# Filling score operands by copies inside SBUF, and computing a bound ahead of the remaining splits

### Which function is being tuned?

```python
STRIDE, LOCAL, D = 4, 8, 8
x = x + 0.5 * ffn(layernorm(x))              # 128 -> 512 -> gelu -> 128
h = layernorm(x)
q, k, v = (heads(h @ w) for w in (q_w, k_w, v_w))      # 16 heads of 8
q = q * sigmoid(unity_scale)
scores = einsum('bhqd,bhkd->bhqk', q, k) / sqrt(D)
scores = where((j % STRIDE == 0) | (abs(i - j) <= LOCAL), scores, -inf)
x = x + einsum('bhqk,bhkd->bhqd', softmax(scores), v) @ o_w + o_b
x = x + 0.5 * ffn(layernorm(x))
```

### What does the change do?

Each part of a block's strided keys now goes from the parts straight into its rows of `KS`, nine copies a block; the queries of block 0 go the same way into `QS`. The parts of the last block have a buffer of their own. VectorE splits the strided keys of blocks 2 and 3 first, then computes the bound and the flag, and only then makes the other splits of both blocks; the wait of ScalarE's sixth exponential is for the last of these. SyncE's order follows. On the untaken path of the flag, the queries of block 0 are written to DRAM from `QS`.

```diff
@@ the buffers of the parts
-        QKP = [PRO[:, o:o + 3 * QB].bitcast(BF16).rearrange("p (i s) -> p i s", i=PARTS) for o in (0, 3 * QB)]
+        LASTP = sb("last_parts", [P, 3 * QB])
+        QKP = [t[:, o:o + 3 * QB].bitcast(BF16).rearrange("p (i s) -> p i s", i=PARTS) for t, o in ((PRO, 0), (PRO, 3 * QB), (PRO, 0), (LASTP, 0))]
...
+        last_splits = [(NB - 2, 0), (NB - 1, 0), (NB - 2, 1), (NB - 2, 2), (NB - 1, 1), (NB - 1, 2)]
+
+        def split_seen(b, part):
+            return 4 * b + 4 if b < NB - 2 else 4 * (NB - 2) + 4 * last_splits.index((b, part)) + 4
@@ SyncE
-            def write_strided(b):
-                sp.wait_ge(split, 4 * b + 4)
+            def load_strided(b):
+                sp.wait_ge(split, split_seen(b, 0))
                 for i in range(PARTS):
-                    sp.dma_start(ks_st[b, i].rearrange("j p k -> p j k"), QKP[b % 2][:, :, SOF:LOF]).then_inc(ks_out[b], 16)
+                    for j in range(PARTS):
+                        r = (i * PARTS + j) * D
+                        sp.dma_start(KS[r:r + D, b, :, :], QKP[b][:, j, SOF:LOF]).then_inc(ld_ks[b], 16)
+
+            def load_q_first():
+                sp.wait_ge(split, 4)
+                for i in range(PARTS):
+                    for j in range(PARTS):
+                        r = (i * PARTS + j) * D
+                        sp.dma_start(QS[r:r + D, :, :, :].rearrange("d g h s -> d (g h) s"),
+                                     QKP[0][:, i, 0:QB]).then_inc(ld_q0, 16)
...
-            def load_strided(b):
-                sp.wait_ge(ks_out[b], 16 * PARTS)
-                sp.dma_start(KS[0:PROD, b, :, :].rearrange("r h k -> r (h k)"),
-                             ks_st[b].rearrange("i j (d h) k -> (i j d) (h k)", h=NH)).then_inc(ld_ks[b], 16)
...
-            write_strided(0)
-            write_q(0)
+            load_strided(0)
+            load_q_first()
             write_local(0)
             for g in range(NG):
                 load_max(0, g, ld_q[g])
                 load_ones(0, g)
-            load_strided(0)
-            write_strided(1)
+            load_strided(1)
             write_local(1)
-            sp.wait_ge(q_out[0], 16 * PARTS)
-            for g in range(NG):
-                load_q(0, g, ld_q[g])
-            load_strided(1)
             for c in range(2):
                 sp.wait_ge(kl_out[c], 16)
-            for g in range(NG // 2):
+            for g in range(NG):
                 load_k(0, g, ld_q[g])
-            write_q(1)
-            write_strided(2)
-            write_strided(NB - 1)
             load_strided(2)
             load_strided(NB - 1)
-            for g in range(NG // 2, NG):
-                load_k(0, g, ld_q[g])
+            write_q(1)
             write_local(2)
             write_q(2)
             write_local(NB - 1)
@@ ScalarE, first unit, sixth exponential
-                                act.wait_ge(split, 4 * NB + 8)
+                                act.wait_ge(split, split_seen(NB - 1, 2))
@@ VectorE
             def split_block(b):
 
                 dve.wait_ge(qk_ready, 3 * b + 3)
-                if b >= 2:
-                    dve.wait_ge(ks_out[b - 2], 16 * PARTS)
-                    dve.wait_ge(kl_out[b - 2], 16)
-                    dve.wait_ge(q_out[b - 2], 16 * PARTS)
                 split_cols(b, slice(0, 2 * QB), 4 * b)
 
-            def split_last(part):
...
+            def split_part(b, part):
+
+                if (b, part) == last_splits[0]:
+                    dve.wait_ge(ld_ks[0], 16 * PARTS * PARTS)
+                    dve.wait_ge(ld_q0, 16 * PARTS * PARTS)
+                    dve.wait_ge(kl_out[0], 16)
                 dve.wait_ge(qk_ready, 3 * b + 1 + part)
...
+                if b == NB - 1:
+                    split_part(NB - 2, 0)
                 if b >= 2:
                     norms(b - 2)
-                if b:
+                if b and b < NB - 1:
                     split_block(b - 1)
-            split_last(0)
             norms(NB - 2)
-            split_last(1)
+            split_part(NB - 1, 0)
             norms(NB - 1)
...
-            split_last(2)
+            for b, part in last_splits[2:]:
+                split_part(b, part)
             dve.wait_ge(flag_set, 1)
```

More of the change, by code:

```diff
@@ L72, in program @@
         q_st = nc.dram_tensor("q_parts", [NB, PARTS, PARTS, P, QB], BF16, kind="Internal").ap()
-        ks_st = nc.dram_tensor("k_strided_parts", [NCH, PARTS, PARTS, P, P], BF16, kind="Internal").ap()
         kl_st = nc.dram_tensor("k_local_parts", [PARTS, P, LK], BF16, kind="Internal").ap()
@@ L196, in program @@
         split = sem("split")
-        ks_out = [sem(f"ks_out{b}") for b in range(NB)]
+        ld_q0 = sem("ld_q_first")
         kl_out = [sem(f"kl_out{b}") for b in range(NB)]
@@ L280, in _ @@
             sp.wait_ge(pads_out, 16 * 4)
-            def write_strided(b):
-                sp.wait_ge(split, 4 * b + 4)
+            def load_strided(b):
+                sp.wait_ge(split, split_seen(b, 0))
                 for i in range(PARTS):
-                    sp.dma_start(ks_st[b, i].rearrange("j p k -> p j k"), QKP[b % 2][:, :, SOF:LOF]).then_inc(ks_out[b], 16)
+                    for j in range(PARTS):
[8 more added lines that the diff above has]
+                                     QKP[0][:, i, 0:QB]).then_inc(ld_q0, 16)
             def write_local(b):
-                sp.wait_ge(split, 4 * b + 4 if b < NB - 1 else 4 * b + 8)
+                sp.wait_ge(split, split_seen(b, 1))
                 sp.dma_start(kl_st[:, :, PADK + 3 * P * b:PADK + 3 * P * (b + 1)].rearrange("j p k -> p j k"),
-                             QKP[b % 2][:, :, LOF:2 * QB]).then_inc(kl_out[b], 16)
+                             QKP[b][:, :, LOF:2 * QB]).then_inc(kl_out[b], 16)
             def write_q(b):
-                sp.wait_ge(split, 4 * b + 4 if b < NB - 1 else 4 * b + 12)
+                sp.wait_ge(split, split_seen(b, 2))
                 for j in range(PARTS):
-                    sp.dma_start(q_st[b, :, j].rearrange("i p s -> p i s"), QKP[b % 2][:, :, 0:QB]).then_inc(q_out[b], 16)
-            def load_strided(b):
-                sp.wait_ge(ks_out[b], 16 * PARTS)
-                sp.dma_start(KS[0:PROD, b, :, :].rearrange("r h k -> r (h k)"),
-                             ks_st[b].rearrange("i j (d h) k -> (i j d) (h k)", h=NH)).then_inc(ld_ks[b], 16)
+                    sp.dma_start(q_st[b, :, j].rearrange("i p s -> p i s"), QKP[b][:, :, 0:QB]).then_inc(q_out[b], 16)
             def load_q(it, g, done):
@@ L353, in _ @@
                 for g in range(NG):
-                    sp.wait_ge(ld_q[g], 16 * SLOT_LOADS)
+                    sp.wait_ge(ld_q[g], 16 * (SLOT_LOADS - 1))
+                sp.wait_ge(ld_q0, 16 * PARTS * PARTS)
+                sp.dma_start(q_st[0].rearrange("i j (d h) s -> (i j d) h s", h=NH), QS[0:PROD, :, :, :].rearrange("r g h s -> r (g h) s")).then_inc(q_out[0], 16)
+                sp.wait_ge(q_out[0], 16)
                 for b in range(NB):
                     sp.wait_ge(kl_out[b], 16)
-                for b in range(NB):
+                for b in range(1, NB):
                     sp.wait_ge(q_out[b], 16 * PARTS)
@@ L537, in _ @@
                 for b in range(NB):
-                    pe.wait_ge(ld_ks[b], 16)
+                    pe.wait_ge(ld_ks[b], 16 * PARTS * PARTS)
                 for it in range(NB):
@@ L644, in _ @@
                     before = (it, g - 1) if g else (it - 1, NG - 1) if it else None
-                    pe.wait_ge(ld_q[g], 16 * SLOT_LOADS * (it + 1))
+                    pe.wait_ge(ld_q[g], 16 * (SLOT_LOADS * (it + 1) - 1))
+                    if it == 0 and g == 0:
+                        pe.wait_ge(ld_q0, 16 * PARTS * PARTS)
                     for s in range(NSTEP):
                         if it == 0 and g == 0 and s < 8 and s % 2 == 0:
-                            pe.wait_ge(ld_ks[s // 2], 16)
+                            pe.wait_ge(ld_ks[s // 2], 16 * PARTS * PARTS)
                         scores(it, g, s)
@@ L937, in split_cols @@
             def split_cols(b, cols, seen):
-                x, p, rest = QK[b % 2][:, cols], QKP[b % 2][:, :, cols], QKR[:, cols]
+                x, p, rest = QK[b % 2][:, cols], QKP[b][:, :, cols], QKR[:, cols]
                 dve.tensor_copy(p[:, 0, :], x).then_inc(split, 1)
@@ L950, in split_block @@
                 dve.wait_ge(qk_ready, 3 * b + 3)
-                if b >= 2:
-                    dve.wait_ge(ks_out[b - 2], 16 * PARTS)
-                    dve.wait_ge(kl_out[b - 2], 16)
-                    dve.wait_ge(q_out[b - 2], 16 * PARTS)
                 split_cols(b, slice(0, 2 * QB), 4 * b)
-            def split_last(part):
-                b = NB - 1
-                out, n = ((ks_out, 16 * PARTS), (kl_out, 16), (q_out, 16 * PARTS))[part]
+            def split_part(b, part):
[3 more added lines that the diff above has]
+                    dve.wait_ge(kl_out[0], 16)
                 dve.wait_ge(qk_ready, 3 * b + 1 + part)
```

(7 more changed lines are left out.)

### Where does the old version spend its time?

How to read it: one execution, slowest core, us unless ns; L and a number is a source line. 1 busy time by engine, 2 the same in 40 slices (tenths; PEclk the granted TensorE clock), 3 DMA queues, 4 the chain that set the end, 5 groups by cost and what they waited for, 6 DMA issues and landing times.

```text
span 285.4 us, 6935 instructions
## 1 busy us (share of the span) xinstructions
PE 249.7 (88%) x2913; PEld 136.1 (48%) x2913; DVE 128.2 (45%) x418; ACT 197.5 (69%) x254; POOL 7.3 (3%) x12
## 2 busy tenths in 40 slices
PE   2598788987808999989999989999899999889985
PEld 0465474846502444435444435434345444476654
DVE  5995649696970112323443235254225321445310
ACT  1754438383645999987899987999887999634430
POOL 9100000000000000000000000000000000000000
PEclk9999999999775999999999999999999999999999
DMA  7830000456989833123113312221230000001111
GB/s 229 222 100 2 0 0 1 142 164 172 234 245 241 286 80 76 46 39 82 46 38 80 80 35 46 80 74 24 65 80 0 2 3 2 2 0 37 40 37 37
DMA packets 26976, 22.62 MB, mean 79 GB/s; under 512 B 7831, under 2 KB 25175, under 8 KB 26923
## 3 DMA queue, kind: packets, MB, share of 16 engines
q1 hardware_dynamic: 25830, 21.80, 28.4%
q10 hardware_dynamic: 1112, 0.34, 0.5%
HBM read 13.98 MB, written 8.35 MB: 78 GB/s over the span
## 4 chain that ended last, share of the span: by engine, by line
PE 78%; DVE 12%; ACT 4%; issue 4%; DMA 1%; DVEq 0%; ACTq 0%
PE ps L586 22%; PE ps L608 22%; PE ps L470 11%; PE ps L429 8%; PE ps L618 3%; PE ps L593 3%; DVE xnorm L849 2%; PE ps L443 2%; PE ps L638 2%; ACT probs_all L795 1%; PE ps L626 1%; PE ps L455 1%; DVE stats L823 1%; PE ps L416 1%; DVE ctx_t L1056 1%
## 5 line engine op out<-in xcount | busy, mean ns | idle before, releaser
L791 ACT ACTIVATE probs_all<-ps 128x1024 f32<-128x1024 f32 x128 | 123.1, 1022 | 20.5 <-PE ps L586 19.9
L586 PE MATMUL ps<-q_slots,k_strided 75*128 75x512 bf16 x256 | 68.0, 390 | 7.9 <-issue 5.4
L608 PE MATMUL ps<-probs_all,v_strided 128*32 128x256 f32 x1024 | 69.0, 388 | 0.0
L608 PEld LDWEIGHTS ps<-probs_all,v_strided 128*32 128x32 f32 x1024 | 27.3, 110 | 32.2 <-issue 11.6
L586 PEld LDWEIGHTS ps<-q_slots,k_strided 75*128 75x128 bf16 x256 | 21.4, 99 | 44.0 <-issue 18.3
L1043 DVE RECIPROCAL rden<-ps 128x16 f32<-128x16 f32 x16 | 4.1, 258 | 71.1 <-PE ps L626 71.1
L702 ACT ACTIVATE gelu_h<-ps,bias_up 128x512 f32<-128x512 f32 x32 | 21.9, 687 | 19.8 <-PE ps L429 19.7
L470 PE MATMUL ps<-down_folded,gelu_h 128*128 128x128 f32 x256 | 30.5, 277 | 2.3 <-ACT gelu_h L702 2.3
L470 PEld LDWEIGHTS ps<-down_folded,gelu_h 128*128 128x128 f32 x256 | 29.2, 192 | 4.9 <-ACT gelu_h L702 2.8
L429 PE MATMUL ps<-xnorm_t,up_folded 128*128 128x512 f32 x64 | 29.3, 600 | 1.7 <-ACT xnorm_t L693 1.0
L1069 DVE SCALAR_TENSOR_TENSOR probs_all<-probs_all,mask_k_sb 128x1024 f32<-128x1024 f32 x16 | 19.6, 1224 | 13.9 <-ACT probs_all L795 13.4
(11 more groups left out here) (100 smaller groups left out, 200.4 us busy)
## 6 DMA issues: line engine op xcount, KB each, us to landing
q_parts<-prologue_or_parts SPq DMA_DIRECT2D x12, 384.0 KB, 5.3
q_slots<-q_parts SPq DMA_DIRECT2D x16, 288.0 KB
k_local<-k_local_parts SPq DMA_DIRECT2D x48, 78.0 KB
k_strided_parts<-prologue_or_parts SPq DMA_DIRECT2D x12, 96.0 KB, 2.9
k_local_parts<-prologue_or_parts SPq DMA_DIRECT2D x4, 288.0 KB, 5.2
k_strided<-k_strided_parts SPq DMA_DIRECT2D x4, 288.0 KB
out<-resid SPq DMA_DIRECT2D x4, 256.0 KB, 2.3
resid<-L_attn_x SPq DMA_DIRECT2D x1, 768.0 KB, 9.9
```

Of the source, the lines that this page charges most:

```text
L586: mm = pe.matmul(PS[:, b0 + i, :], KS[:, ch, G * g + h, :], QS[:, g, h, :], start=True, stop=True)
L608: mm = pe.matmul(PS[VC * h:VC * (h + 1), 6 + n % 2, 0:QB // 2], VS[:, ch, at:at + VC], probs, start=(ch == 0 and r == 0), stop=False, skip ...
L791: act.activation(PE_[:, ch // 2, 2 * m:2 * m + 2, ch % 2, :], PS[:, b0:b0 + 2, :], ACT.Exp).then_inc(p_ready, 1)
```

### How fast was the old version?

| what | value |
|---|---|
| median of three runs | 289.97 us (288.9 to 295.09) |
| the profiled execution: its own time, its span | 287.14 us, 285.4 us |
| busy TensorE / ScalarE / VectorE | 249.7 / 197.5 / 128.2 us |
| transfers between SBUF and DRAM: read, written | 13.98 MB, 8.35 MB |
| granted clock, 72 to 78 us / 82 to 86.6 us / 100 to 110 us | 0.72 / 0.54 / 1.00 |
| share in which the DMA engines are busy, 72 to 78 / 78 to 82 / 82 to 86.6 us | 0.97 / 0.93 / 0.72 |

### Faster or slower?

Run time went up by 3.4%.

The changed kernel takes 299.64 us (median of ten runs, 296.68 to 302.1) against 288.8 us before (also of ten; the 289.97 us ahead is of the first three): 1.034 times, 95% interval 1.029 to 1.039. It is slower, and above the forecast range of 286 to 291 us. The profiled execution of the change took 301.44 us, with a span of 299.6 us against 285.4 us. The ratios compare runs of like state, while the profiled executions of this kernel, of the one with rows nine apart and of the one with the keys through DRAM are among their slower ones, so these traces are read for order, waits and rates and not for the total (the 14.2 us between the two spans are 5.0%).

What follows compares the result with a forecast made beforehand. The prediction took VectorE's chain to the flag as the bound, with block 3's squares and sums close behind. A flag 0.5 us earlier and a wait 0.5 to 1 us shorter gave 1 to 1.5 us: 288.7 us, range 286.0 to 291.0.

Steps and rivals of the forecast that it cites:

- DMA is busy but off this chain: by the order of issue, the first scores' operands should have landed well before the flag.: Between projections and first scores: the chain runs through VectorE to the flag at 82.02 us; transfers do not hold it up.
- The strongest way to a slower kernel: SyncE's copy issues taking 0.7 us instead of 0.49: keys of blocks 2 and 3 some 5 us late, about 293 us.
- The flag comes about 0.5 us earlier.: VectorE's flag before the first scores, at 82.02 us: at most 1.1 us comes free, less the earlier sum's delay.
- almost 5 us less of VectorE's work: Before the flag: splits of block 2 and block 3's local keys leave, block 2's strided split of about 1.1 us enters.
- the earlier sum: TensorE's sum at 73.31 us: the strided split before the second norms delays it and block 3's projections some 0.6 us.
- the 1 to 1.5 us that were forecast: Whole kernel: total gain from the earlier flag, about 0.5 us, and TensorE's shorter wait after it, 0.5 to 1 us.
- The 4.55 us after the flag, perhaps 0.5 to 1 us shorter since fewer bytes are under way.: TensorE's wait between the flag and its first score: stays for the most part, perhaps 0.5 to 1 us shorter.

### Why was the prediction wrong?

The main cause of the loss is where the copies inside SBUF end. Each copy ends in eight neighbouring rows, and such copies land at about 62 GB/s (72 to 78 us of the changed kernel, against 239 GB/s in that stretch of the kernel before). With the same copies ending in eight rows that lie nine apart the kernel took 291.0 us, 1.002 times the kernel before (0.9985 to 1.0053), instead of 1.034 times: the loss is gone within that interval, and 125 GB/s instead of 75 move from 66 to 72 us. That kernel leaves out the same order of rows in the other operands, so it shows the cause and is no finished repair.

- **"DMA is busy but off this chain: by the order of issue, the first scores' operands should have landed well before the flag."** This step failed. It took the copies to land like the writes of 128 rows that they replace, and gave them a price by bytes and issues alone. The 1.18 MB of queries were issued in 6.28 us and filled the queue: the write of block 0's local keys to DRAM, issued behind them, landed after 16.1 us where such a write took 5.2 us (median) before. That wait put the flag at 91.04 us instead of 82.02 and the first scores 9.7 us later; the strided keys of block 3, last in the same queue, came later still, and their scores began at 106.79 us instead of 94.22. The change does move fewer bytes (20.27 MB instead of 22.62), and that says nothing about how fast they land.
- **The new wait of VectorE was not priced.** The strided split of block 2 goes into block 0's buffer and so waits for all of block 0's transfers; the prediction gave this wait no term. It was 8.14 us, on the chain to the flag. But it is the form in which the slow landing is paid, not a cause by itself: with a buffer of its own for block 2 the flag came 6.9 us earlier, and the kernel was not faster (1.044 times the kernel before), since the scores then waited 5.75 and 2.02 us for the strided keys instead.
- **The strongest way to a slower kernel was named on the right queue and with the wrong mechanism.** It was SyncE's issue at 0.7 us a copy, which would bring the keys of blocks 2 and 3 some 5 us late, for 293 us. An issue took about 0.61 to 0.67 us, near that, and with the rows nine apart the scores of block 3 did begin 5.1 us later than before, yet that kernel's 1.002 times shows no cost, and the kernel with all 36 copies of strided keys and the queries through DRAM took 1.0008 times the kernel before (0.9957 to 1.0058). So the issues are not the main cause. With the queries copied and the keys through DRAM it was 1.027 times (1.017 to 1.037): the queries' copies bring most of the loss by the middle value, and about half at the low end.
- **"The flag comes about 0.5 us earlier."** The forecast that almost 5 us less of VectorE's work would hardly move the flag held: with both kinds of copies undone and the rest kept, VectorE idles 3.88 us before the last norms, for TensorE's sum of the squares. The small remainder had the wrong sign: the earlier sum was held back by 1.2 us instead of 0.6, and the flag came at 83.19 us instead of 82.02. The time, 0.999 times (0.995 to 1.003), shows neither a gain nor a loss; the 1 to 1.5 us that were forecast lie at the edge of its interval.
- **"The 4.55 us after the flag, perhaps 0.5 to 1 us shorter since fewer bytes are under way."** They became 5.2 us (flag at 91.04, first scores at 96.28), with the DMA engines busy 0.49 of that wait and 95 GB/s moved, where it had been 0.72 and 182 GB/s in the wait before. So fewer bytes on the way did not shorten it. With both kinds of copies undone it was 5.4 us, with the queries alone through DRAM 7.3 us. One packet of the DMA queue for instructions falls into the wait in each of these kernels; whether TensorE waits for it, and what else the wait consists of, was not tried.

Why neighbouring rows are slow the runs show only from outside: the rate follows the rows. The Trainium skill, "SBUF — State Buffer", in "Door 1: The DMA port swizzle", says that the DMA side reaches SBUF through 16 ports, that four neighbouring partitions share a port, and that a port carries some 27 GB/s. By that, eight rows from a multiple of eight lie on two ports, an estimate of 54 GB/s; the trace's 62 GB/s lie near it, somewhat above, and rows nine apart, which that table puts on eight ports, did move twice as much. The Trainium skill's page "DMA: Bandwidth & Descriptors" has a rival, in "Why a DMA increments its semaphore by 16 and not by 1": the number of DMA engines is the largest, up to 16, that divides the outer dimension of both sides, here eight for 8 rows and 128. A busy share of 0.57 would fit that too, but the kernel with rows nine apart has the same outer dimensions and lost nothing that can be measured, so it isn't what costs the time here.

### What carries over to other kernels?

Price a copy inside SBUF by the rows that it ends in, and not by its bytes: copies into eight neighbouring rows moved 62 to 75 GB/s here, and because they share a queue with everything issued after them, the bill comes at another wait, here VectorE's for a buffer. When rows of an operand may be in any order (a contraction is such a case), an order in which each copy's rows lie apart is worth trying first, with all operands laid out alike; such a kernel was not run here, and what the other order would cost the other transfers is open. And before taking a wait off an engine, look for what else the line behind that wait feeds: with a further buffer for block 2 the flag came 6.9 us earlier and nothing was won.

### What did the runs show of the hardware?

- Eight neighbouring rows as the end of a copy gave 62 to 75 GB/s, eight rows nine apart 120 to 125 GB/s, with the same pieces. These are means over stretches of 6 and 7 us in which other transfers ran too; while the nine copies of queries ran into rows nine apart, slices of 0.85 us show 149 to 178 GB/s. Nine copies of 128 KB in 5.86 us of issue would be at most 201 GB/s, an estimate from these numbers.
- A copy of 128 pieces cost SyncE 0.61 us or a little more, of 256 bytes or of 1 KB each alike, while the small loads of 10 to 12 KB cost 0.28 us in the free queue.
- A late start is paid twice on TensorE: in the changed kernel it was busy 2.72 of the 7 us from 92 to 99 us, and from 99 to 107 us its granted clock is 0.50, between waits for keys, so scores that are there run at the lower of its two levels, 1.2 GHz (four matmuls in 1.89 us, against 1.04 us at full clock). The kernel before had 0.96 from 92 to 100 us.
